# A four-part block (time mix, channel mix, two attentions, gelu layer) on one core: loops over the batch written out, attention reordered, some work moved between engines and layers

## The edit

1. In time mix, attention and the last layer all batches are written out; no hardware loop is left there.
2. The statistics of time mix's norm move from VectorE's `bn_stats` and `bn_aggr` to ScalarE: four activations per batch, whose sums give minus the mean and the sum of squared differences.
3. In attention, ScalarE evaluates the high parts of the next q and k first in their pair, VectorE the low parts before the minima, and the copy of v's second half is placed ahead of the exponentials of its pair.
4. Two stage tiles and the last layer's b1 are shared: the first two chunks of w2 and b1 are loaded in the attention phase, and ScalarE adds b1 to the first two groups there (`ff_pre`). In the last layer the second batch's x is loaded before the remaining weights.

```diff
@@ LayerNorm
+    def scalar_moments(self, act, n, par, unused):
+        act.wait_ge(self.x_loaded.sem, self.x_loaded.all(n))
+        ...
+        for t in range(TT):
+            r = act.activation(unused[:, t, :], self.x[par][:, t, :], ACT.Copy, scale=-1.0 / C,
+                               accum_out=self.moments[:, t, 0:1])
+        r.then_inc(self.stats_done.sem, 1)
+        act.wait_ge(self.stats_done.sem, self.stats_done.all(n))
+        for t in range(TT):
+            r = act.activation(unused[:, t, :], self.x[par][:, t, :], ACT.Square, bias=self.moments[:, t, 0:1],
+                               accum_out=self.moments[:, t, 1:2])
+        r.then_inc(self.moments_done.sem, 1)
@@ time_mix, vector, step
-                        if u == 1:
-                            ln.vector_moments(dve, n + 2, par, with_eps=False)
@@ time_mix, scalar, step
                 if prev_batch:
                     norm_std(n - 1)
                 if second_next:
+                    ln.scalar_moments(act, n + 2, par, unused_row)
                     ln.scalar_std(act, n + 2, eps[:, 0:1])
                 g_out(n, par)
@@ the loops, here those of attention
     step(0, 0, 0, first=True)
-    with eng.Fori(0, B // 2 - 1) as i:
-        for par in (1, 0):
-            step(i * 2 + (2 - par), par, 0)
+    for n in range(1, B - 1):
+        step(n, n % 2, 0)
@@ attentions, vector, step
                     mask_scores(n, par, layer, s)
+                    if s == 2:
+                        proj_low(n, q_hi_done, qT_parts, b_q[layer], 1, 1, q_split)
+                    ...
                     for h in (2 * s, 2 * s + 1):
                         lowest(n, par, layer, h)
@@ attentions, scalar, step
                     if second and s == 1:
                         next_weights(n - 2, (6, 7), out_ps)
+                    if s == 2:
+                        proj_high(n, q_ps, qT_parts, b_q[layer], 1, 1, q_hi_done)
+                    ...
                     if s >= 2:
                         for h in (2 * s - 4, 2 * s - 3):
                             prob_copy(n, h)
                     ...
+                    if s == 3:
+                        v_copy(n, par, 1)
                     for h in (2 * s, 2 * s + 1):
                         exps(n, par, h)
                     if s == 3:
                         ln_out(n + 1, 0, later)
-                        v_copy(n, par, 1)
@@ attentions, scalar, end
+            def ff_pre(g):
+                for c in range(CT):
+                    act.wait_ge(ff_hidden_ps.sem, CT * g + c // 2 * 2 + 2)
+                    act.activation(shared.ff_pre[g][:, c, :], shared.two_banks(2 + 2 * g)[:, c, :], ACT.Identity,
+                                   bias=shared.ff_b1[:, g * CT + c:g * CT + c + 1])
@@ mlp, sync, first
-                sp.dma_start(b1[:, :], weights["b1"]).then_inc(first_in.sem, 16)
+                ...
+                for i in (2, 3):
+                    split.sync_load(sp, i)
                 sp.dma_start(x[0][:, :, :], ...).then_inc(x_loaded.sem, 16)
-                for i in range(len(chunks)):
+                ...
+                load(1, 1)
+                for i in range(4, len(chunks)):
                     split.sync_load(sp, i)
@@ mlp, scalar, first
-                pre_copy(0, 0)
+                act.sem_inc(pre_done.sem, 2)
                 for i in range(2):
                     split.scalar_hi(act, i)
```

More of the change, by code:

```diff
@@ L93, in __init__ @@
         self.ff_vecs = sb("ff_vecs", [P, 2, CT])
+        self.ff_b1 = sb("ff_b1", [P, FF // P])
+        self.stage = [sb(f"stage{i}", [P, CT * L]) for i in range(4)]
+        self.ff_pre = [self.stage[2 + i][:, :].rearrange("p (c l) -> p c l", l=L) for i in range(2)]
         self.banks = ctx.enter_context(nc.psum_tensor("shared_banks", [P, 8, C], F32))
@@ L100, in two_banks, with over_first_and_batches, over_four_stages @@
         return self.banks[:, i:i + 2, :].rearrange("p b (t l) -> p (b t) l", l=l)
-def over_batches(eng, first, step, last):
-    first()
-    with eng.Fori(0, B // 2 - 1) as i:
[L107 to L113, removed]
+def over_first_and_batches(first, step, last):
     first()
     step(0, 0, True)
-    with eng.Fori(0, B // 2 - 1) as i:
-        for par in (1, 0):
-            step(i * 2 + (2 - par), par)
+    for n in range(1, B - 1):
+        step(n, n % 2)
     last(B - 1, 1)
-def over_four_stages(eng, start, step, finish):
+def over_four_stages(start, step, finish):
     start()
[L126 to L132, removed]
+    for n in range(B):
+        step(n, n % 2, n > 0, n < B - 1, n < B - 2)
     finish(B - 1)
@@ L177, in vector_moments @@
         dve.tensor_scalar(self.var[:, :], self.moments[:, :, 1], EPS, None, ALU.add).then_inc(self.var_done.sem, 1)
+    def scalar_moments(self, act, n, par, unused):
+        act.wait_ge(self.x_loaded.sem, self.x_loaded.all(n))
+        act.sem_inc(self.passed.sem, 1)
+        if n:
+            act.wait_ge(self.moments_done.sem, self.moments_done.all(n - 1))
+        for t in range(TT):
[7 more added lines that the diff above has]
+        r.then_inc(self.moments_done.sem, 1)
     def gpsimd_rstd(self, pool, n):
@@ L184, in scalar_std @@
         act.wait_ge(self.moments_done.sem, self.moments_done.all(n))
-        act.activation(self.rstd[:, :], self.moments[:, :, 1], ACT.Sqrt, bias=eps).then_inc(self.std_done.sem, 1)
+        act.activation(self.rstd[:, :], self.moments[:, :, 1], ACT.Sqrt, scale=1.0 / C, bias=eps)\
+           .then_inc(self.std_done.sem, 1)
     def vector_rstd(self, dve, n):
@@ L237, with __init__ @@
 class SplitWeights:
-    def __init__(self, ctx, nc, name, sem, chunks, stages=4):
+    def __init__(self, ctx, nc, name, sem, chunks, stages=4, shared=()):
         self.chunks = chunks
         self.STAGES = stages
-        self.stage = [ctx.enter_context(nc.sbuf_tensor(f"{name}_stage{i}", [P, CT * L], F32))
-                      for i in range(self.STAGES)]
+        self.stage = list(shared) + [ctx.enter_context(nc.sbuf_tensor(f"{name}_stage{i}", [P, CT * L], F32))
+                                     for i in range(stages - len(shared))]
         self.staged = [sem(f"{name}_staged{i}", 0) for i in range(self.STAGES)]
@@ L301, in time_mix @@
         unused = sb("unused", [P, 1])
+        unused_row = sb("unused_row", [P, TT, C])
         warm = sb("warm", [P, L])
@@ L501, in _ @@
             start()
[L502 to L508, removed]
+            for n in range(B):
+                step(n, n % 2, n > 0, n < B - 1, n < B - 3)
             finish(B - 1)
@@ L707, in finish @@
                 gate(n, n % 2)
-            over_four_stages(dve, start, step, finish)
+            over_four_stages(start, step, finish)
         @block.gpsimd
@@ L847, in start @@
             def start():
+                ln.scalar_moments(act, 0, 0, unused_row)
                 ln.scalar_std(act, 0, eps[:, 0:1])
@@ L857, in start @@
                 widen(0, 0, 0)
+                ln.scalar_moments(act, 1, 1, unused_row)
                 ln.scalar_std(act, 1, eps[:, 0:1])
@@ L909, in finish @@
                 store(n)
-            over_four_stages(act, start, step, finish)
+            over_four_stages(start, step, finish)
         @block.tensor
@@ L1121, in finish @@
                     output(n, 0, t)
-            over_four_stages(pe, start, step, finish)
+            over_four_stages(start, step, finish)
 def channel_mix(nc, held, x_in, x_out, weights, shared):
@@ L1424, in _, with over_two_layers @@
             next_projections()
-def over_two_layers(eng, start, step, finish):
+def over_two_layers(start, step, finish):
     start()
     step(0, 0, 0, first=True)
-    with eng.Fori(0, B // 2 - 1) as i:
-        for par in (1, 0):
-            step(i * 2 + (2 - par), par, 0)
+    for n in range(1, B - 1):
+        step(n, n % 2, 0)
     step(B - 1, 1, 0, next_layer=1)
@@ L1436, in over_two_layers @@
     step(B + 1, 1, 1, prev_layer=1, second=True)
[L1437 to L1440, removed]
+    for n in range(B + 2, 2 * B - 1):
+        step(n, n % 2, 1)
     step(2 * B - 1, 1, 1, next_layer=2, next_batch=False)
@@ L1467, in attentions @@
                         for g, w in enumerate((wq, wk, wv)) for c in (0, 2)]
+        next_chunks += [(ff_weights["w2"][:, k:k + 2, :], None, None, C) for k in (0, 2)]
         vecs = shared.att_vecs
@@ L1500, in attentions @@
         ff_vecs_in = sem("ff_vecs_in", 0)
-        resplit = SplitWeights(ctx, nc, "at_next", sem, next_chunks, 2)
+        ff_hidden_ps = sem("ff_hidden_ps", 0)
+        resplit = SplitWeights(ctx, nc, "at_next", sem, next_chunks, 2, shared.stage[:2])
         passed = sem("passed", 0)
@@ L1608, in step @@
                 if second_layer == 2:
-                    for i in range(8, 10) if next_layer is None else range(10, 14):
+                    for i in range(8, 10) if next_layer is None else range(10, 16):
                         resplit.sync_load(sp, i)
@@ L1617, in finish @@
```

(71 more changed lines are left out.)

25 lines of the change are left out of this document (9 added, 16 removed).

## What the kernel has to compute

```python
# time mix: a recurrent layer over the rows of a batch
xa = _ln(x, ln1_w, ln1_b)                     # norm over the 512 channels
sx = previous_row(xa) - xa
t = jnp.tanh((xa + sx * maa_x) @ maa_w1)      # five mixers
xw, xk, xv, xr, xg = (xa + sx * (maa + m) ...)
r, k, v, g = xr @ Wr.T, xk @ Wk.T, xv @ Wv.T, silu(xg @ Wg.T)
def step(s, inp):                             # per head, s is 16 x 16
    a = k_l[..., :, None] * v_l[..., None, :]
    out = einsum('bhs,bhst->bht', r_l, faaaa * a + s)
    return a + w_l[..., None] * s, out
y = group_norm(outs); x = x + (y * g) @ Wo.T
# channel mix: x = x + sigmoid(xr2 @ fWr.T) * (square(relu(xk2 @ fWk.T)) @ fWv.T)
# self attention, then cross attention (16 heads of 32 channels)
scores = einsum('bhqd,bhkd->bhqk', q, k) / sqrt(32)
scores = scores * mask - 10000.0 * (1.0 - mask)
x = x + merge_heads(softmax(scores) @ v) @ w_ao + b_ao
# last layer
x = x + gelu(_ln(x) @ w1 + b1) @ w2 + b2      # 512 -> 2048 -> 512
```

## The kernel as it stood

| what | value |
|---|---|
| median of 3 runs | 2086.58 us (2081.33 to 2087.13) |
| profiled execution, its own time | 2090.42 us |
| span of that execution in the profile | 2088.6 us |
| TensorE matmul (PE) busy | 1870.8 us (90%) |
| VectorE (DVE) busy | 1582.2 us (76%) |
| ScalarE (ACT) busy | 975.4 us (47%) |
| GpSimd (POOL) busy | 487.0 us (23%) |

### Its profile

How to read it: one execution, slowest core, us unless ns; L and a number is a source line. 1 busy time by engine, 2 the same in 40 slices (tenths; PEclk the granted TensorE clock), 3 DMA queues, 4 the chain that set the end, 5 groups by cost and what they waited for, 6 DMA issues and landing times. The chain is left out here.

```text
span 2088.6 us, 36030 instructions
## 1 busy us (share of the span) xinstructions
PE 1870.8 (90%) x12938; PEld 1503.4 (72%) x12938; DVE 1582.2 (76%) x2713; ACT 975.4 (47%) x2376; POOL 487.0 (23%) x238
## 2 busy tenths in 40 slices
PE   9879979989985599899898999999899877999998
PEld 7657657657652388778787787777777666898897
DVE  5899998999999477577676778777677756666664
ACT  2323323333322354467676777777677722322321
POOL 1354453554445000000000011111111022233321
PEclk9989999999998799999999999999999898999999
DMA  5455555545553323210101113111112131000000
GB/s 198 112 119 142 144 133 118 145 130 132 141 130 97 126 90 121 102 35 33 33 32 33 52 47 107 47 47 46 48 47 77 59 122 48 21 20 20 20 20 21
DMA packets 65407, 167.75 MB, mean 80 GB/s; under 512 B 9552, under 2 KB 20688, under 8 KB 56400
## 3 DMA queue, kind: packets, MB, share of 16 engines
q1 hardware_dynamic: 60880, 157.06, 26.0%
q10 hardware_dynamic: 4352, 8.39, 1.1%
HBM read 140.27 MB, written 25.17 MB: 79 GB/s over the span
## 5 line engine op out<-in xcount | busy, mean ns | idle before, releaser
L725 POOL TENSOR_TENSOR tm_unit<-tm_unit,tm_kT 128x2040 f32<-128x2040 f32 x64 | 266.6, 4166 | 368.3 <-DVE tm_unit L624 230.5
L1844 ACT ACTIVATE at_prob<-at_low,at_low_min 128x256 f32<-128x256 f32 x512 | 254.2, 500 | 181.5 <-DVE at_low_min L1658 176.7
L1650 DVE TENSOR_TENSOR at_low<-shared_banks,at_mask_neg 128x512 f32<-128x512 f32 x256 | 164.7, 685 | 181.9 <-PE shared_banks L1973 181.8
L617 DVE TENSOR_TENSOR_SCAN tm_unit<-tm_wide,tm_unit 128x512 f32<-128x512 f32 x256 | 291.7, 1201 | 0.4
L269 PE MATMUL shared_banks<-shared_lnT_hi,shared_w_hi 128*128 128x256 f32 x896 | 259.5, 290 | 6.1 <-ACT ff_pre L2355 4.3
L271 PE MATMUL shared_banks<-shared_lnT_hi,shared_w_lo 128*128 128x256 f32 x896 | 254.8, 284 | 0.0
L270 PE MATMUL shared_banks<-shared_lnT_lo,shared_w_hi 128*128 128x256 f32 x896 | 254.7, 284 | 0.0
L1658 DVE CUSTOM_DVE_ANT_0 at_low<-at_low,at_mask_add 128x256 f32<-128x256 f32 x512 | 202.6, 452 | 0.0
L1780 POOL TENSOR_TENSOR at_res<-at_res,at_bo 128x1024 f32<-128x1024 f32 x16 | 38.7, 2417 | 667.6 <-DMA at_res<-x_stage 667.6
L269 PEld LDWEIGHTS shared_banks<-shared_lnT_hi,shared_w_hi 128*128 128x128 f32 x896 | 172.7, 193 | 14.1 <-ACT ff_pre L2355 4.5
L270 PEld LDWEIGHTS shared_banks<-shared_lnT_lo,shared_w_hi 128*128 128x128 f32 x896 | 172.7, 193 | 1.0
(11 more groups left out here) (246 smaller groups left out, 4418.9 us busy)
## 6 DMA issues: line engine op xcount, KB each, us to landing
tm_unit<-v_rows SPq DMA_DIRECT2D x64, 1024.0 KB
at_x<-x_stage SPq DMA_DIRECT2D x16, 512.0 KB, 4.0
at_res<-x_stage SPq DMA_DIRECT2D x16, 512.0 KB
x_stage<-at_res SPq DMA_DIRECT2D x16, 512.0 KB
ff_stage<-in_w SPq DMA_DIRECT2D x10, 512.0 KB, 4.5
cm_x<-x_stage SPq DMA_DIRECT2D x9, 512.0 KB, 5.6
tm_x<-in_x SPq DMA_DIRECT2D x8, 512.0 KB, 15.0
tm_res<-in_x SPq DMA_DIRECT2D x8, 512.0 KB, 12.5
```

The costliest lines, as they stand in the source:

```text
L617: r = dve.tensor_tensor_scan(buf[:, i, :], decays, buf[:, i, :], 0.0, ALU.mult, ALU.add)
L725: pool.tensor_tensor(buf[:, :, 1:L], buf[:, :, 1:L], kT[par][:, c, 1:L].unsqueeze(1).broadcast_to([P, UW, L - 1]), ALU.mult)\
L1650: dve.tensor_tensor(low[h % LIVE][:, :, :], ps_score[h % 2][:, :, :], mask_neg[m][:, :, :], ALU.mult)\
L1844: r = act.activation(prob[h % LIVE][:, t, :], low[h % LIVE][:, t, :], ACT.Exp, bias=low_min[h % LIVE][:, t:t + 1], scale=-1.0, accum_out=r ...
```

## Measured

The edit saved 1.6% of the run time.

The changed kernel takes 2053.81 us (median of 4 runs, 2049.83 to 2054.60), against 2086.86 us for the kernel before in the same comparison (2081.33 to 2087.27). The ratio is 0.9844, 95% interval 0.9823 to 0.9865: 33 us, 1.6% faster.

The account below looks back on a forecast made before the run. Limits: in time mix a loop through TensorE, ScalarE and VectorE, in attention TensorE. From 2086.6 us, time mix +9, attention -25 and last layer's start -12 gave about 2059 us, 8 times in 10 between 2038 and 2080.

Parts of the forecast that it names:

- the loop edges: Attention: five edges removed, 14.2 us of waits at the first score matmul; time mix: one edge, about 3 us back.
- Statistics on ScalarE: Time mix: g comes about 3.0 us later; VectorE waits about 2 us per batch more than it saves, +12 us.
- way to a slower kernel: Late g costs 21 us over seven batches, attention's waits only change name, last layer gains nothing: 2100 us; slower by over 0.3%: 0.07.
- Attention's order: Attention: early copy of v's second half removes most of TensorE's 16.5 us wait; early q and k splits worth little.
- Start of the last layer: Last layer: earlier weights, bias, first activations and x load save 12 of 18.9 us of TensorE and VectorE waits.

## Review

### Why the prediction held, and which of its terms were wrong

The main cause of the measured outcome is the writing out of the loops. With the loops written out and nothing else changed, the kernel takes 2050.46 us, as fast as the whole change at 2053.81 us. The other parts cancel: the statistics on ScalarE cost 21 us, and the new order of attention (10.5 us) and the earlier start of the last layer (7.8 us) give nearly as much back. The predicted 2059 us, with a range of 2038 to 2080 us, lies close because two terms that were too small, the loops' gain and the statistics' cost, stood on opposite sides; in part that is luck.

- **The term that was mis-sized most: the loop edges.** The prediction took the waits booked as issue (time in which nothing that the profile shows held TensorE up) at the first score matmul, 14.2 us in attention, and from them about 3 us for the one edge in time mix. Measured, the written-out loops give 28.4 us in attention and 9.1 us in time mix. It also counted five edges because there were five waits; there are three edges, and TensorE stood still twice at two of them, 3.05 and 2.20 us at the first. In attention only 13.2 us of the gain are idle time; 15.2 us are busy time, because the clock stood at its lower level of 1.2 GHz for 64.9 us before and for 34.1 us after, and the same 6192 matmuls ran slower. That idle time alone brings the clock down was shown in the changed kernel, which has no such loop, with three pauses of 4.1 us, in which TensorE had to wait for GpSimd: the mean clock in the window of 6 us behind a pause was 0.63, 0.75 and 0.82, and attention grew by 14.8 us for 12.3 us of booked waits. That is 4.9 us per pause against 9.5 us per loop edge. The clock stood at its lower level for as long behind the three edges as behind the three pauses, 17 us; some 7 us of the 28.4, an estimate, come from lower clock elsewhere, and whether the loops have a part in that is open. For time mix the kernel before has a single issue wait of 7.8 us at its one edge, which the sum left out. The last layer's two edges, which the prediction did not count, were worth no more than 1.3 us.

The Trainium skill, in "Runtime: NRT & Kernel Launch", section "Instruction fetch mechanics", says that a taken branch breaks the sequential fetch of instructions when its target isn't held, and that kernels therefore prefer unrolling. The waits at the back edges of time mix and attention agree, as they are gone in the written-out kernel; that they are waits for instructions was not measured, and at the last layer's two back edges no such wait stands. "TensorE: Matmul & The Clock Gate", section "Loop structure matters more than you think", also of the Trainium skill, says that a long wait for DMA between matmuls lets TensorE go cold. Here TensorE waited for GpSimd and not for DMA; the clock of 0.63 behind a pause of 4.1 us agrees as to the wait.

- **Statistics on ScalarE: right in sign and in the delay, too small, and wrong in what was set against it.** The prediction said that the four passes ahead of the copy of g delay it by 3.0 us, that TensorE's projection of v and the mixer behind it wait for it, and that VectorE waits longer than it saves, 2 us per batch, +12 us. With the statistics back on VectorE time mix takes 695.4 us in place of 716.2 us, so the cost is 21 us (26 us against a kernel with the changed time mix that was measured in the same series). The wait for g goes from 3.7 to 22.8 us, VectorE's wait for the mixer from 24.9 to 61.1 us. When the same passes were moved into ScalarE's wait for the variance, the steady period fell by 3.0 us per batch, the whole delay, to 76.5 us; with the statistics on VectorE it is 76.3 us. So the delay counted in full, and VectorE's saving counted for nothing. The prediction had set the saving against the delay, but the time saved came back as waiting: VectorE's wait for the mixer in six steady batches is 3.9 us with the statistics on VectorE and 12.4 us with them in ScalarE's wait. The 37.7 us of this wait from which the prediction started were mostly not of the steady batches: 15.8 us were, 9.0 of them one wait at the loop edge. The prediction had the delay in full in seven batches, 21 us, only as its way to a slower kernel; that much was measured, and the loops gave more than it had allowed for.

- **Attention's order: about right, not for the reason given.** The prediction left about 11 us of its 25 for the early copy of v, from 16.5 us of waits for v, and called the early splits of q and k worth little. The new order is worth 10.5 us between the profiles with and without it, 14.0 us when it is undone alone. The wait for v is 25.7 us when the 9.2 us booked as issue at the same matmul are counted, and it is all gone; but 12.3 us of a new wait, for the copy of the norm, stand in its place. The splits are not worth little: with the splits early and the copy late, attention takes 818.3 us, 34 us more than with both late, since VectorE's early split of q pushes the exponentials, and with them the copy of v, back.

- **Start of the last layer: -12 us said, -9.1 us measured,** 1.3 of them from the loops: the prediction took too much of the waits. VectorE's 5.1 us wait for x is gone as expected. The wait for the low parts of the weights fell only from 13.8 to 10.6 us, because VectorE, which makes them, works without a gap of 1 us in the layer's first 50 us. What the preloaded weights and what the earlier x are worth apart was not tried.

### What to carry to other kernels

A wait that the profile books at a loop's back edge can be only part of its price where TensorE is the limit: look at the granted clock and the matmuls per window behind it, and compare a step with an edge to a step without one, since not every edge costs. Work moved to an engine with much idle time can cost its full length where it stands ahead of a result that others wait for; put it into a wait of that engine, where it cost nothing here in the steady batches. And of two reorderings in one chain, try each alone: one may only pay with the other.

### What the runs showed of the hardware that was not expected

With a wait of up to 2.5 us in every step of attention the clock fell again and again. Of 118 windows of 6 us, from 60 us after the start of attention on, 22 had a granted clock below 0.97 where only the copy of v was moved back behind the exponentials (mean of all 118: 0.955). In the changed kernel there were 5 (mean 0.988), all in its last 50 us; its wait in each step is 0.8 us. ScalarE's pass with a sum took 0.62 us (copy) and 0.71 us (square) over 128x512, and the read of the sum 0.19 us.
